# Two mod rows of an adaLN block moved to TensorE, in the last pair's step, and the variance of y read from the bank

**Profiler page.** The page is one execution under the profiler, slowest core; times in us unless marked ns, Lnnn a source line. Parts: engine busy times, 40 slices in busy tenths (PEclk is TensorE's granted clock), DMA queues, the critical chain, the costliest instruction groups (busy, mean ns, idle before and its releaser), DMA issues.

```text
span 280.8 us, 6172 instructions; the slowest of 8 cores (276.3 to 280.8 us)
## 1 busy us (share of the span) xinstructions
PE 266.4 (95%) x2068; PEld 235.5 (84%) x2068; DVE 211.5 (75%) x453; ACT 150.0 (53%) x334; POOL 171.0 (61%) x158
## 2 busy tenths in 40 slices
PE   6879999999999999999999999999989799999990
PEld 6456898989989899898998998989967699988980
DVE  5727688878988779798788898877967955685833
ACT  4425655565456565555564654746482347676520
POOL 7017598595785956968759569396598025534230
PEclk9986999999999999999999999999999979999998
DMA  7999438948446976555774654657517302575002
GB/s 151 194 348 292 113 99 196 284 158 210 128 105 166 225 192 178 83 162 179 222 190 112 175 156 86 213 125 137 123 43 139 75 0 77 158 209 155 5 6 81
DMA packets 15253, 41.76 MB, mean 149 GB/s; under 512 B 1840, under 2 KB 6128, under 8 KB 12912
## 3 DMA queue, kind: packets, MB, share of 16 engines
q1 hardware_dynamic: 15216, 41.30, 56.9%
HBM read 40.74 MB, written 0.56 MB: 147 GB/s over the span
## 4 chain that ended last, share of the span: by engine, by line
PE 83%; DVE 8%; DMA 4%; issue 2%; SPq 1%; ACT 1%; DVEq 0%; ACTq 0%
PE bank L1184 17%; PE bank L1186 15%; PE bank L1185 15%; PE bank L1363 4%; DMA w_mod_sb<-w_mod_dram 4%; PE bank L1429 3%; PE bank L1558 3%; PE bank L1436 3%; PE bank L1553 3%; PE bank L1555 3%; PE bank L1430 3%; PE bank L1393 2%; PE bank L1383 2%; PE bank L1376 2%; PE bank L1350 1%
## 5 line engine op out<-in xcount | busy, mean ns | idle before, releaser
L479 POOL TENSOR_TENSOR w_lo<-w_raw,w_hi 128x512 fp32r<-128x512 f32 x84 | 118.5, 1426 | 35.1 <-ACT w_hi L560 33.9
L1184 PE MATMUL bank<-hT_hi,w_hi 128*128 128x256 f32 x312 | 92.6, 297 | 0.0
L1186 PE MATMUL bank<-hT_hi,w_lo 128*128 128x256 f32 x312 | 88.3, 283 | 0.0
L1185 PE MATMUL bank<-hT_lo,w_hi 128*128 128x256 f32 x312 | 88.3, 283 | 0.0
L1184 PEld LDWEIGHTS bank<-hT_hi,w_hi 128*128 128x128 f32 x312 | 59.7, 191 | 5.0 <-issue 2.6
L1185 PEld LDWEIGHTS bank<-hT_lo,w_hi 128*128 128x128 f32 x312 | 59.6, 191 | 0.6
L1186 PEld LDWEIGHTS bank<-hT_hi,w_lo 128*128 128x128 f32 x312 | 59.5, 191 | 0.0
L560 ACT CAST w_hi<-w_raw 128x512 fp32r<-128x512 f32 x96 | 58.3, 618 | 1.6 <-PE bank L1558 1.3
L495 POOL TENSOR_TENSOR c_dec<-cT,e_cum 128x256 f32<-128x256 f32 x16 | 13.8, 862 | 46.1 <-ACT cT L638 44.8
L968 DVE SCALAR_TENSOR_TENSOR wb_sum<-o_raw,col,wb_sum 128x512 f32<-128x512 f32 x16 | 21.9, 1370 | 0.5
L844 DVE TENSOR_TENSOR w_lo<-w_raw,w_hi 128x512 fp32r<-128x512 f32 x12 | 14.5, 1205 | 8.4 <-ACT w_hi L560 8.4
(11 more groups left out here) (198 smaller groups left out, 556.9 us busy)
## 6 DMA issues: line engine op xcount, KB each, us to landing
w_raw<-w_blocks_dram SPq DMA_DIRECT2D x14, 1024.0 KB, 5.9
w_raw<-w_blocks_dram SPq DMA_DIRECT2D x16, 512.0 KB, 5.2
o_raw<-w_out_dram SPq DMA_DIRECT2D x16, 256.0 KB, 5.8
w_mod_sb<-w_mod_dram SPq DMA_DIRECT2D x4, 1024.0 KB, 10.4
cum_b<-cum_rows_scratch SPq DMA_DIRECT2D x30, 128.0 KB, 7.9
w_mod_sb<-w_mod_dram SPq DMA_DIRECT2D x8, 256.0 KB, 9.3
w_raw<-w_blocks_dram SPq DMA_DIRECT2D x8, 256.0 KB, 8.0
xin<-x_dram SPq DMA_DIRECT2D x3, 256.0 KB, 4.5
```

The source lines that it names most:

```text
L479: nc.gpsimd.tensor_tensor(w_lo[m % 2][:, part], w_raw[m % 2][:, part], w_hi[m % 2][:, part].bitcast(F32), ALU.subtract).then_inc(wlo_pool, 1)
L1184: nc.tensor.matmul(bank, lhsT=hi_l, rhs=hi_r, start=start, stop=False)
L1185: nc.tensor.matmul(bank, lhsT=hi_l, rhs=lo_r, start=False, stop=False)
L1186: return nc.tensor.matmul(bank, lhsT=lo_l, rhs=hi_r, start=False, stop=stop)
```

**Starting point.**

- time, median of 3 runs: 284.66 us (283.55 to 284.85)
- the profiled execution's own time: 282.54 us
- its span, slowest core: 280.8 us
- TensorE (PE) busy: 266.4 us, 95%
- VectorE (DVE) busy: 211.5 us, 75%
- ScalarE (ACT) busy: 150.0 us, 53%
- GpSimd (POOL) busy: 171.0 us, 61%
- chain that ended last: PE 83%, DVE 8%, DMA 4%, issue 2%

**Task.**

```python
mod = (_silu(c) @ wmod).reshape(1, 6, 1, -1)
sa, ca, ga, sb, cb, gb = (mod[:, n] for n in range(6))
ga = (2 * (ga >= 0) - 1) * jnp.maximum(jnp.abs(ga), 0.25)      # gb likewise
h = _layernorm(x) * (1 + ca) + sa
# _L0_attn_ref(h):
x_t, z_t, b_t, c_t, a_log = split(h @ W_in.T)                  # 32 heads of 64
states = states * exp(-exp(a_log)) + x_t[..., None] * b_t[..., None, :]   # over the tokens
y = (einsum('bhpn,bhn->bhp', states, c_t) + x_t * D) * silu(z_t)
y = (y - y.mean(-1)) * rsqrt(y.var(-1) + 1e-5) * gamma + beta
x = x + ga * (y @ W_out.T)
h = _layernorm(x) * (1 + cb) + sb
x = x + gb * (gelu(h @ proj1.T + b1) @ proj2.T + b2)
```

**Patch.**

`late_row` makes sb and cb in the last pair's step with four matmuls each into four groups of 32 rows of a bank; ScalarE copies them to the tile from which TensorE makes the columns. VectorE's `late_mod` is left with ga (pairs 0 to 3) and gb. The gate row is made in pairs 5 to 8. The weights of gb are loaded behind the last pair. VectorE copies only the mean of y from the bank and reads the other operand from the bank; EPS is added in the same operation. GpSimd adds the beta row to the second row chunk, VectorE to the first.

```diff
@@ -50,7 +50,7 @@
 
 
 
-GA_AT, GB_AT = 3 * KT - 1, 2 * KT + 1
+GA_AT, GB_AT = KT + 1, 2 * KT + 1
 HALVES = (slice(0, E // 2), slice(E // 2, E))
 OUT_PARTS = ((slice(0, E),), HALVES)
 GATE_STEPS, SIGN, ONE = 4, -2 ** 31, 0x3f800000
@@ -212,9 +212,10 @@
         out_psum = sem("out_psum")
         wsums_psum, mrow_psum, mrow_ready, s2_ready, xbeta_ready = \
             (sem(n) for n in ("wsums_psum", "mrow_psum", "mrow_ready", "s2_ready", "xbeta_ready"))
+        xbeta_pool = sem("xbeta_pool")
         shifted_psum = sem("shifted_psum")
-        ystat_psum, ystat_read, yvar_ready, ystd_ready = \
-            sem("ystat_psum"), sem("ystat_read"), sem("yvar_ready"), sem("ystd_ready")
+        ystat_psum, ymean_ready, yvar_ready, ystd_ready = \
+            sem("ystat_psum"), sem("ymean_ready"), sem("yvar_ready"), sem("ystd_ready")
         yrstd_ready = sem("yrstd_ready")
         tables_ready = sem("tables_ready")
         gated, x1_ready, gb2_ready, xout_ready = \
@@ -359,8 +360,10 @@
 
                 if v - 2 < GA:
                     sp.wait_ge(mod_psum, v - 1)
+                elif v == CB:
+                    sp.wait_ge(modsum_step, KT)
                 else:
-                    sp.wait_ge(modsum_step, KT * (v - 2 - GA + 1))
+                    sp.wait_ge(mod_psum, SB + 1)
                 sp.dma_start(w_mod_sb[v % 2][:], w_mod[v]).then_inc(wmod_loaded[v % 2], 16)
 
             def load_cums(n):
@@ -419,8 +422,8 @@
                 if cur == 0:
                     load_mod(SB)
                     sp.dma_start(b2_row[:], b2.partition_broadcast(P)).then_inc(b2_loaded, 16)
-                if cur in (KT, 2 * KT):
-                    load_mod(GA + cur // KT + 1)
+                if cur == KT:
+                    load_mod(CB)
                 load_after_split(m)
 
             def carried():
@@ -445,6 +448,7 @@
                 step(u, u + 1)
             step(PAIRS - 1, None)
 
+            load_mod(GB)
             for m in range(PAIRS + 2, BLOCKS - 2):
                 load_after_split(m)
             place_carried(sp, "sp", carried)
@@ -514,10 +518,8 @@
                 if nxt is None:
 
                     pool.wait_ge(s2_ready, 1)
-                    for c in range(OC):
-                        pool.wait_ge(x_loaded[c + 1], 16)
-                        nc.gpsimd.tensor_tensor(x_beta[:, c, :], x_beta[:, c, :], wb_sum[:], ALU.add)\
-                            .then_inc(xbeta_ready, 1)
+                    pool.wait_ge(x_loaded[2], 16)
+                    nc.gpsimd.tensor_tensor(x_beta[:, 1, :], x_beta[:, 1, :], wb_sum[:], ALU.add).then_inc(xbeta_pool, 1)
                 if nxt is not None:
 
                     i = cur % 2
@@ -684,9 +686,14 @@
                 if nxt is not None:
                     out_high(nxt)
                     x_columns(nxt)
+                if nxt is None:
+                    act.wait_ge(mod_psum, SB + 1)
+                    nc.scalar.copy(mod_sum[SB], ps[0][:]).then_inc(row_act_ready, 1)
                 split_high(m, 2)
                 if nxt is None:
                     split_high(m, 3)
+                    act.wait_ge(mod_psum, CB + 1)
+                    nc.scalar.copy(mod_sum[CB], ps[2][:]).then_inc(row_act_ready, 1)
                     fetch_table(ACT.Sqrt)
                 if nxt is not None:
                     c_columns(nxt)
@@ -745,7 +752,7 @@
             act.wait_ge(y_psum, PAIRS - 1)
             nc.scalar.copy(minus_means[:], ps[0][:, 0:OWN]).then_inc(mrow_ready, 1)
             act.wait_ge(yvar_ready, 1)
-            nc.scalar.activation(yv[:, 1, :], yv[:, 2, :], ACT.Sqrt, bias=eps_col[:]).then_inc(ystd_ready, 1)
+            nc.scalar.activation(yv[:, 1, :], yv[:, 0, :], ACT.Sqrt).then_inc(ystd_ready, 1)
 
             row_std(1, OC)
             fetch_table(ACT.Gelu)
@@ -824,7 +831,7 @@
                     dve.wait_ge(wmod_loaded[v % 2], 16 * (v // 2))
                     ins = nc.vector.tensor_scalar(dst, src, scale, None, ALU.mult)
                 else:
-                    dve.wait_ge(modsum_step, KT * (v - GA) + k)
+                    dve.wait_ge(modsum_step, KT * int(v == GB) + k)
                     ins = nc.vector.scalar_tensor_tensor(dst, src, scale, dst, ALU.mult, ALU.add)
                 ins.then_inc(modsum_step, 1)
 
@@ -1051,8 +1058,8 @@
                     if cur == GA_AT:
                         dve.wait_ge(mod_psum, GA + 1)
                     gate_part(cur - GA_AT, gate_a, ps[5], 0)
-                if cur is not None and cur < KT * (GB - GA):
-                    late_mod(GA + cur // KT, cur % KT)
+                if cur is not None and cur < KT:
+                    late_mod(GA, cur)
 
             def carried():
                 for j in range(EARLIER):
@@ -1107,14 +1114,16 @@
             step(PAIRS - 1, None)
 
 
+            dve.wait_ge(s2_ready, 1)
+            dve.wait_ge(x_loaded[1], 16)
+            nc.vector.tensor_tensor(x_beta[:, 0, :], x_beta[:, 0, :], wb_sum[:], ALU.add).then_inc(xbeta_ready, 1)
             dve.wait_ge(ystat_psum, 1)
-            nc.vector.tensor_copy(yst[:], ps[5][:, 0:4 * OC].rearrange("p (c n) -> p c n", c=OC)).then_inc(ystat_read, 1)
-            dve.wait_ge(ystat_read, 1)
-            mean, meansq = yst[:, :, 0], yst[:, :, 2]
-            link(nc.vector.tensor_tensor(yv[:, 3, :], mean, mean, ALU.mult))
-            nc.vector.tensor_tensor(yv[:, 2, :], meansq, yv[:, 3, :], ALU.subtract).then_inc(yvar_ready, 1)
-            dve.wait_ge(yvar_ready, 1)
-            link(nc.vector.tensor_scalar(yv[:, 0, :], yv[:, 2, :], EPS, None, ALU.add))
+            stats = ps[5][:, 0:4 * OC].rearrange("p (c n) -> p c n", c=OC)
+            nc.vector.tensor_copy(yst[:, :, 0], stats[:, :, 0]).then_inc(ymean_ready, 1)
+            dve.wait_ge(ymean_ready, 1)
+            link(nc.vector.tensor_tensor(yv[:, 3, :], yst[:, :, 0], stats[:, :, 0], ALU.mult))
+            nc.vector.scalar_tensor_tensor(yv[:, 0, :], stats[:, :, 2], EPS, yv[:, 3, :], ALU.add, ALU.subtract)\
+                .then_inc(yvar_ready, 1)
             dve.wait_ge(ystd_ready, 1)
             inverse_root(link, yv[:, 0, :], yv[:, 1, :], yv[:, 2, :], yv[:, 3, :], (yrstd_ready, 1))
             dve.wait_ge(yrstd_ready, 1)
@@ -1123,7 +1132,7 @@
                 nc.vector.scalar_tensor_tensor(t_row[:, c, :], ps[6 + c][:], yv[:, 2, c:c + 1], gate_a[:],
                                                ALU.mult, ALU.mult).then_inc(gated, 1)
                 dve.wait_ge(gated, c + 1)
-                dve.wait_ge(xbeta_ready, c + 1)
+                dve.wait_ge(*((xbeta_ready, 1) if c == 0 else (xbeta_pool, 1)))
                 nc.vector.tensor_tensor(x1[:, c, :], t_row[:, c, :], x_beta[:, c, :], ALU.add).then_inc(x1_ready, 1)
 
             def mixed_row(c):
@@ -1132,7 +1141,7 @@
 
             def second_columns():
 
-                dve.wait_ge(mod_psum, CB + 1)
+                dve.wait_ge(modcol_psum, CB)
                 for v in (SB, CB):
                     nc.vector.tensor_scalar(mod_col[:, v - 1, :], ps[5][:, KT * v:KT * (v + 1)], float(v == CB), None,
                                             ALU.add).then_inc(modcol_ready, 1)
@@ -1336,6 +1345,14 @@
                                                    skip_group_check=True)
                 return ins
 
+            def late_row(v, bank):
+
+                pe.wait_ge(wmod_loaded[v % 2], 16 * (v // 2))
+                for k in range(KT):
+                    ins = nc.tensor.matmul(bank[k * HEADS:(k + 1) * HEADS, :], lhsT=cc_wide[:, k, :],
+                                           rhs=w_mod_sb[v % 2][:, k, :], start=True, stop=True, skip_group_check=True)
+                ins.then_inc(mod_psum, 1)
+
             def step(cur, nxt):
                 if cur is not None:
                     u, i = cur, cur % 2
@@ -1363,6 +1380,10 @@
                             ins = nc.tensor.matmul(ps[4 + a][:, part], lhsT=bT[i][head, part], rhs=cT[i][head, part],
                                                    start=True, stop=True)
                     ins.then_inc(scores_psum, 1)
+                if nxt is None:
+
+                    pe.wait_ge(cT_ready, PAIRS)
+                    late_row(SB, ps[0])
                 if nxt is not None:
                     since(pe, cT_ready, nxt)
                     project(B_, nxt, 0, bT_psum)
@@ -1382,6 +1403,9 @@
                             head = slice(HD * a, HD * (a + 1))
                             nc.tensor.matmul(ps[4][head, part], lhsT=x_tok[i][:, c, head], rhs=dec[i][:, a, part],
                                              start=c == 0, stop=False, skip_group_check=True)
+                if nxt is None:
+
+                    late_row(CB, ps[2])
                 if nxt is not None:
                     since(pe, gate_ready, nxt)
                     project(X_, nxt, 1, xT_psum)
@@ -1413,6 +1437,7 @@
                     nc.tensor.matmul(ps[1][:], lhsT=ones[:], rhs=wb_sum[:], start=True, stop=True).then_inc(wsums_psum, 1)
```

(9 more changed lines are left out.)

**Outcome.** The edit saved 1.1% of the run time.

| | before | after |
|---|---|---|
| median, first comparison | 284.66 us (283.55 to 285.43) | 280.83 us (280.47 to 282.54) |
| ratio, first comparison | | 0.9886, 95% interval 0.9854 to 0.9919 |
| median, second comparison | 281.79 us (280.83 to 282.55) | 280.40 us (279.67 to 282.05) |
| ratio, second comparison | | 0.9967, 95% interval 0.9946 to 0.9988 |
| span of the profiled execution | 280.8 us | 280.7 us |

The kernel is faster in both, by less than 2%. In each comparison the two kernels ran beside each other on one chip. A few executions of the experiments took 300 to 311 us, with cores of one die at a lower clock; all medians and ratios are without them.

A forecast was written before the change was run, and what follows sets the result against it. The prediction took TensorE to bound the pairs and one chain through TensorE, VectorE and ScalarE to bound the seam. It summed 3.1 - 2.0 - 0.3 = 0.8 us longer than 284.66, giving 285.4 us, between 283.2 and 287.2.

The forecast's parts named there:

- the cost of a mod row: Behind the last pair: one row of four 512-column matmuls on TensorE bounded at 1.9 to 2.9 us, taken as 2.0 us.
- 3.1 had been forecast: Ahead of y, last pair: two mod rows at 2.0 us less 0.9 us idle delay y by about 3.1 us.
- 0.9 had been booked: Seam: TensorE idles 0.47 us ahead of each of two matmul groups, so about 0.9 us of the rows is free.
- the prediction's sum: Whole change: 3.1 - 2.0 - 0.3 = 0.8 us longer, 285.4 us.
- the strongest way to the other side: Seam: column groups overlap fully, 1.0 us a row, delay 1.1 us, kernel 282.9 us; faster had chance 0.24.
- The 2.0 us for the variance: Seam: two tiny VectorE operations of 1.18 and 1.19 us take 0.2 us each from the bank, about 2.0 us back.
- Moving one add off GpSimd: Seam: GpSimd's second x add, 1.3 us, leaves, but VectorE's add may wait for the remaining split; nothing booked.
- The 0.3 us for TensorE's idle time ahead of the second norm: Ahead of the norm's transposes: less time in which TensorE idles may return 0.3 us, by estimate.
- The pairs: In the pairs, bound by TensorE: eight mod-vector operations off VectorE and an earlier gate row return close to nothing.

**Why the prediction was wrong.**

The forecast was 285.4 us, slower than 284.66, between 283.2 and 287.2. The kernel took 280.83 us beside 284.66, and 280.40 us beside 281.79 (ratio 0.9967, 0.9946 to 0.9988) when both were timed again: faster.

**The main cause of the measured outcome** is the chain behind the last pair, from the state matmul that ends y to the first output row: 2.10 us shorter on every core (8.46 to 6.36 us). The two mod rows, which TensorE now makes ahead of y, take back 0.76 us. Before, two operations on two elements per partition, in the variance of y, both operands in SBUF, took 1.18 and 1.19 us, each until a GpSimd operation beside it ended; with one operand read straight from the PSUM bank that TensorE wrote they take 0.16 us. With that edit alone the stage is 1.00 us shorter and the kernel took 280.15 us beside 281.62 (ratio 0.9944, 0.9921 to 0.9967); with the add of one chunk of x moved from GpSimd to VectorE as well it is 1.57 us shorter, 280.48 us (0.9953, 0.9925 to 0.9981). The other parts without these two, that is the mod rows on TensorE, the earlier gate row and the later load of gb's weights, gave 1.0015 (0.9992 to 1.0038).

The Trainium skill, "SBUF — State Buffer", section "Who interferes with whom", says that a VectorE instruction with two SBUF inputs contends with a GpSimd instruction that reads SBUF, and one with at most one such input does not, outside the two-port modes. The traces agree: 1.18 us with two, 0.16 us with one.

**The step that failed is the cost of a mod row.** It was booked at 2.0 us, near the lower end of a bound of 1.9 to 2.9 us from two rows of the kernel's start: six matmuls of 256 columns in 1.45 us and three of 512 columns in 2.14 us. Measured: 1.07 us for four of 512. The rows at the start did not show TensorE's own cost, as the weights were just landing. The three matmuls of 512 columns began at 9.43, 9.87 and 10.53 us, just behind the landings of their weight quarters at 9.29, 9.82 and 10.48 us, and the profile merges them into one line with only the first wait. Of the six of 256 columns the last two did not begin before 17.25 us, behind the landing of the last quarter at 17.20 us. In the last pair the weights have long landed, and the four matmuls, each with its own 32 rows of the bank, start within 0.02 us of one another. Put into one group of rows they took 3.62 us, and the kernel 286.87 us. So two rows cost 1.98 us on TensorE (0.99 to the next start, twice). Only 0.76 us of that delays y, where 3.1 had been forecast: the other 1.2 us falls in time in which TensorE waited anyway (0.9 had been booked).

With 0.76 in place of 3.1 the prediction's sum is 1.54 us shorter instead of 0.8 us longer. The prediction had named this as the strongest way to the other side, groups that overlap fully at 1.0 us a row, and had given 0.24 to a faster kernel.

The Trainium skill, "TensorE: Matmul & The Clock Gate", Part 3 on packing small matmuls, gives 2.38 times for three column tiles of 32 output rows and 512 columns. Here four gave 3.62 / 1.07 = 3.4 times.

**The 2.0 us for the variance** agrees with the 2.10 us of the stage by luck. The variance alone gives 1.00 us, as the wait for GpSimd then passes to a later operation between SBUF tiles, which takes 1.20 us. Moving one add off GpSimd, booked at nothing, brings it to 1.57. The rest, 0.53 us, comes with the mod rows: they delay y, so that GpSimd's splits end 1.8 us behind the start of the state matmul and no longer 3.3. VectorE's operation that makes the low part of y (`y_lo`) then takes 0.43 us instead of 0.88, its add starts 2.96 us behind the state matmul's start instead of 3.55, and the copy of the mean behind it 4.65 us instead of 5.24.

**The 0.3 us for TensorE's idle time ahead of the second norm** did not show. The stage from the first output row to the first MLP activation took 11.50 us after the change and 11.49 to 11.51 us before it on six of eight cores; only the two cores whose clock had fallen to 1.2 GHz took longer, 12.06 and 11.71 us. The kernel before with that time filled by eight more matmuls kept its clock at 2.4 GHz there and showed no gain (1.0012, 0.9988 to 1.0036).

**The pairs**, the sixteen steps over two heads each ahead of that chain, were to give close to nothing; they give 0.32 us. One pair, the ninth, went from 11.50 to 11.19 us, which is what an ordinary pair takes; in it the kernel before asked for the 1 MB of gb's weights and began the vector cb on VectorE. Which of the two cost it was not tried. The fifth pair takes 11.50 us after the change too, where it has such a load but no new vector, which speaks for the load.

With the measured terms the sum is 0.76 - 2.10 - 0.32 = -1.66, so 1.66 us less, and the second comparison has 1.4 us less by the medians (by the interval 0.3 to 1.5). The first had 3.8 us by the medians and at least 0.8% by its interval. No traced stage of any core shows the further 2 us; they go with the first comparison's runs of before (284.66 us, where the later ones had medians of 281.62 and 281.79 us). Those runs left no trace beyond one execution of 282.54 us, so why they were longer stays open.

**What to carry to other kernels.**

On a chain of tiny VectorE operations, look beside each at GpSimd: one that takes seven times its usual time and ends with a GpSimd operation waits for it, and reading an operand straight from the bank takes it out of that wait. Look then at the operations behind it, as the wait can pass to one of them: here the bank alone gave 1.00 of the 2.10 us. Time the parts of a change apart: the mod rows with the gate row and the load, the larger part of this edit, gave nothing that shows by themselves. A cost read from rows in which every operand was just landing is the transfer's, not the engine's; look for the landing times before using it. Compare stages between fixed points of one core, since the slowest core's span also holds when it happened to start (33.99 to 38.20 us to the first pair on the cores of the two kernels' first traces).

**What the hardware showed that was not expected.**

In the first execution after the change six of the eight cores were granted a clock of 0.81 for 7 to 15 us of the MLP, which took 42.68 us in the median and up to 43.60 instead of 41.84. Windows of that execution, core 1 and core 2 (busy us and instructions of TensorE, its weight loads, VectorE, ScalarE and GpSimd, then the granted clock, DMA share and GB/s):

```profile
240.00:247.00 7.00, 7.00 (x50) 6.49 (x49) 5.31 (x8) 4.76 (x10) 3.57 (x3) 1.00 0.73 178
```

```profile
240.00:247.00 7.00, 7.00 (x41) 6.38 (x40) 5.09 (x8) 4.49 (x9) 2.86 (x3) 0.81 0.75 208
```

Core 2 gets 41 matmul passes done where core 1 gets 50. In the second execution of the same kernel every core had 1.00 there, and no other trace of this case has this level, so the change does not bring it each time; what set it off stays open. The Trainium skill, "TensorE: Matmul & The Clock Gate", Part 1, tells of a peak-current limiter that takes a whole die to 13/16 (0.81) of the clock; the level agrees, but cores 0 and 1, on the die of cores 2 and 3, stayed at 1.00.
